# Second attention: means of squares as two float32r products of split squares, taken two steps later

### What is the reference?

```python
def _L1_attn_ref(hidden_states, Wq, Wk, Wv, Wo, g_weight):
    ...
    qf = taylor_exp(q)
    kf = taylor_exp(k)
    A_qk = jnp.einsum('bhnd,bhmd->bhnm', qf, kf)
    A_qk = jnp.tril(A_qk)
    y = jnp.einsum('bhnm,bhme->bhne', A_qk, v)
    rms = jax.lax.rsqrt(jnp.mean(y * y, axis=-1, keepdims=True) + RMS_EPS)
    y = y * rms * g_weight
    y = y.transpose(0, 2, 1, 3).reshape(b, l, NUM_HEADS * HEAD_DIM)
    return y @ Wo.T

x = x + _L0_attn_ref(_layernorm(x), L0_attn_Wq, L0_attn_Wk, L0_attn_Wv)
x = x + _L0_ffn_ref(_layernorm(x), ...)
x = x + _L1_attn_ref(_layernorm(x), ...)
x = x + _L1_ffn_ref(_layernorm(x), ...)
```

### What was edited?

`square_parts` is new on VectorE: it rounds the squares to float32r and subtracts that part to get the rest. `mean` becomes two accumulated float32r products, one for each part. The matrix of 1/64 is copied once by GpSimd into a float32r tile. `mean` moves from steps 3 and 8 to steps 4 and 10, `result_rstd` from 4 and 10 to 5 and 11, and `normalise` of chunk 0 from step 10 to step 0 of the next pair, that of chunk 1 from 4 to 5.

```diff
@@ -1122,7 +1122,10 @@
 
     tri, means = (spare[:, n // 2, n % 2, :] for n in range(2))
     v_sb = sb("v_sb", [P, KT, P])
+    means_r = sb("means_r", [P, P], F32R)
     y_square, log_mean, rstd = (work[:, CH * n:CH * (n + 1)] for n in range(3))
+    y_parts = sb("y_parts", [P, 2, CH], F32R)
+    s_yhi, s_ylo = sem("s_a_yhi"), sem("s_a_ylo")
 
     norm, next_norm = norms[2], norms[3]
     s_masks, s_g = sem("s_masks"), sem("s_g")
@@ -1167,6 +1170,7 @@
 
                 nc.gpsimd.memset(means[DV1 * h:DV1 * (h + 1), DV1 * h:DV1 * (h + 1)], 1.0 / DV1).then_inc(s_masks, 1)
                 pool.wait_ge(s_masks, 4 + h)
+            nc.gpsimd.tensor_scalar(means_r[:], means[:], 1.0, None, ALU.mult).then_inc(s_masks, 1)
             pool.wait_ge(s_w1, 16 * 5)
             nc.gpsimd.tensor_scalar(g_half[:], g_half[:], 0.5, None, ALU.mult).then_inc(s_g, 1)
 
@@ -1248,10 +1252,12 @@
 
             def mean(q):
 
-                pe.wait_ge(s_ysq, q + 1)
+                pe.wait_ge(s_ylo, q + 1)
                 if q:
                     pe.wait_ge(s_log, q)
-                nc.tensor.matmul(banks[3][:, :], means[:], y_square, start=True, stop=True).then_inc(s_mean, 1)
+                for n in range(2):
+                    mm = nc.tensor.matmul(banks[3][:, :], means_r[:], y_parts[:, n, :], start=(n == 0), stop=(n == 1))
+                mm.then_inc(s_mean, 1)
 
             def pair(g):
                 if g % GROUP_PAIRS == 0:
@@ -1267,7 +1273,7 @@
                         sums(g - 1, N + i - LAG)
                     if i == 1:
                         values(g, 1)
-                    if i == 3 and g:
+                    if i == 4 and g:
                         mean(2 * g - 1)
                     if i == 4 and g in EARLY_TASK:
                         pe.wait_ge(s_vcopy, 2 * g + 2)
@@ -1278,7 +1284,7 @@
                         consumed(EARLY_TASK[g])
                         project(0, 0, range(PAIRS), lambda t: banks[2][:, P * t:P * (t + 1)])
                         pe.wait_ge(s_added, 1)
-                    if i == 8:
+                    if i == 10:
                         mean(2 * g)
                     if i == 8 and g in LATE_TASK:
                         if g in EARLY_TASK:
@@ -1295,7 +1301,7 @@
                 if pairs[-1] == PAIRS - 1:
                     mm.then_inc(s_o, 1)
 
-            pe.wait_ge(s_masks, 5)
+            pe.wait_ge(s_masks, 6)
             pe.wait_ge(s_w1, 16 * 5)
             for g in range(2 * PAIRS):
                 if g == PAIRS + 1:
@@ -1329,7 +1335,7 @@
                 q = 2 * g + c
                 act.wait_ge(s_sum, N * g + LAST[c])
                 if q:
-                    act.wait_ge(s_mean, q)
+                    act.wait_ge(s_ylo, q)
                 nc.scalar.activation(y_square, banks[c][:, :], ACT.Square, scale=0.5).then_inc(s_ysq, 1)
 
             def result_rstd(q):
@@ -1359,7 +1365,7 @@
                         second_part(LATE_TASK[g - 1])
                     if i == 2 and g:
                         result_square(g - 1, 1)
-                    if i == 4 and g:
+                    if i == 5 and g:
                         result_rstd(2 * g - 1)
                     if i == 6 and g in EARLY_TASK:
                         perform(EARLY_TASK[g])
@@ -1367,7 +1373,7 @@
                         result_square(g, 0)
                     if i == 8 and g in EARLY_TASK:
                         second_part(EARLY_TASK[g])
-                    if i == 10:
+                    if i == 11:
                         result_rstd(2 * g)
                     if i == 10 and g in LATE_TASK:
                         perform(LATE_TASK[g])
@@ -1414,6 +1420,15 @@
                     mm = nc.vector.tensor_scalar(tile[:, :, q0:CH], tile[:, :, q0:CH], 1.0, None, ALU.add)
                 mm.then_inc(s_weight, 1)
 
+            def square_parts(g, c):
+                q = 2 * g + c
+                dve.wait_ge(s_ysq, q + 1)
+                if q:
+                    dve.wait_ge(s_mean, q)
+                nc.vector.tensor_copy(y_parts[:, 0, :], y_square).then_inc(s_yhi, 1)
+                dve.wait_ge(s_yhi, q + 1)
+                nc.vector.tensor_tensor(y_parts[:, 1, :], y_square, y_parts[:, 0, :].bitcast(F32), ALU.subtract).then_inc(s_ylo, 1)
+
             def normalise(g, c):
                 q = 2 * g + c
                 dve.wait_ge(s_rstd, q + 1)
@@ -1430,12 +1445,16 @@
             def pair(g):
                 copy_values(g, 0)
                 for i in range(N):
-                    if i == 4 and g:
+                    if i == 3 and g:
+                        square_parts(g - 1, 1)
+                    if i == 5 and g:
                         normalise(g - 1, 1)
                     if i == 6 and g in EARLY_TASK:
                         perform(EARLY_TASK[g])
-                    if i == 10:
-                        normalise(g, 0)
+                    if i == 0 and g:
+                        normalise(g - 1, 0)
+                    if i == 8:
+                        square_parts(g, 0)
                     if i == 11 and g in LATE_TASK:
                         perform(LATE_TASK[g])
                     weights(g, i)
@@ -1456,7 +1475,7 @@
                 tiles = x[:, KT * bt + 4 * r:KT * bt + 4 * r + 4, :]
                 nc.vector.tensor_tensor(tiles, bank[:, :].rearrange("p (t d) -> p t d", t=4), tiles, ALU.add).then_inc(s_added, 1)
 
-            dve.wait_ge(s_masks, 5)
+            dve.wait_ge(s_masks, 6)
             dve.wait_ge(s_g, 1)
             for g in range(PAIRS + 1):
                 pair(g)
@@ -1470,6 +1489,8 @@
             nc.vector.tensor_scalar(w_out, ints[:, 2, :], QSCALE * QSCALE, None, ALU.mult).then_inc(s_scaled, 1)
             for g in range(PAIRS + 1, 2 * PAIRS):
                 pair(g)
+            normalise(2 * PAIRS - 1, 0)
+            square_parts(2 * PAIRS - 1, 1)
             for c in range(2):
                 next_norm.vector_low(dve, c, norm_banks[c], x_ffn)
             normalise(2 * PAIRS - 1, 1)
```

### What did one profiled run look like?

The page is one execution under the profiler, slowest core; times in us unless marked ns, Lnnn a source line. Parts: engine busy times, 40 slices in busy tenths (PEclk is TensorE's granted clock), DMA queues, the critical chain, the costliest instruction groups (busy, mean ns, idle before and its releaser), DMA issues. The chain is left out here.

```text
span 966.1 us, 16244 instructions
## 1 busy us (share of the span) xinstructions
PE 910.5 (94%) x6172; PEld 422.8 (44%) x6172; DVE 652.4 (68%) x1130; ACT 590.7 (61%) x1022; POOL 86.0 (9%) x141
## 2 busy tenths in 40 slices
PE   5799999999999999989999998999999999999997
PEld 2122322232222322378887883433333733333486
DVE  6999889988999995456555566655555375555443
ACT  3078888878888888732243326667666366676531
POOL 1000000000000002013232320000100000000000
PEclk8589999999999999969998998999999999999999
DMA  1301001001100100021111571520440106000001
GB/s 55 39 2 30 12 17 25 2 2 23 19 2 2 35 2 2 1 91 49 50 34 33 88 98 26 73 33 1 66 66 1 33 18 80 2 1 1 1 1 44
DMA packets 33435, 28.05 MB, mean 29 GB/s; under 512 B 3856, under 2 KB 32976, under 8 KB 33360
## 3 DMA queue, kind: packets, MB, share of 16 engines
q1 hardware_dynamic: 29400, 23.42, 13.6%
q10 hardware_dynamic: 3960, 3.61, 2.4%
HBM read 9.52 MB, written 1.05 MB: 11 GB/s over the span
## 5 line engine op out<-in xcount | busy, mean ns | idle before, releaser
L740 DVE TENSOR_REDUCE tops<-pair 128x1 f32<-128x1024 f32 x256 | 304.8, 1220 | 34.5 <-PE pair L435 28.0
L626 ACT ACTIVATE probs<-bank 128x512 f32<-128x512 f32 x496 | 268.6, 594 | 66.7 <-PE bank L449 62.8
L1325 ACT ACTIVATE probs<-pair 128x1024 f32<-128x1024 f32 x192 | 151.0, 812 | 73.0 <-PE pair L1229 72.7
L449 PE MATMUL bank<-first_arena,k_op 59*128 59x512 bf16 x464 | 160.8, 387 | 12.6 <-DMA first_arena<-neg_t 8.0
L435 PE MATMUL pair<-k_op,first_arena 56*128 56x512 bf16 x480 | 167.1, 394 | 3.4 <-DMA first_arena<-parts 1.4
L458 PE MATMUL bank<-probs,v_op 128*32 128x256 f32 x2048 | 164.5, 393 | 2.1 <-ACT probs L626 0.4
L1245 PE MATMUL bank<-probs,v_sb 128*64 128x512 f32 (+3 forms) x768 | 165.5, 511 | 0.0
L955 PE MATMUL pair<-x_parts,w_parts 128*128 128x512 f32 x384 | 104.8, 424 | 5.9 <-DVE work L1035 4.5
L449 PEld LDWEIGHTS bank<-first_arena,k_op 59*128 59x128 bf16 x464 | 39.9, 93 | 142.9 <-ACT probs L626 113.2
L1414 DVE TENSOR_SCALAR probs<-probs 128x1024 f32<-128x1024 f32 (+3 forms) x160 | 84.7, 530 | 25.9 <-ACT probs L1325 25.1
L1005 ACT ACTIVATE work<-pair 128x512 f32<-128x512 f32 x64 | 37.8, 598 | 103.7 <-PE pair L955 100.3
(11 more groups left out here) (143 smaller groups left out, 795.4 us busy)
## 6 DMA issues: line engine op xcount, KB each, us to landing
second_arena<-parts SPq DMA_DIRECT2D x48, 128.0 KB, 4.5
first_arena<-parts SPq DMA_DIRECT2D x49, 64.0 KB
first_arena<-parts ACTq DMA_DIRECT2D x24, 128.0 KB, 4.7
first_arena<-parts SPq DMA_DIRECT2D x24, 128.0 KB, 4.3
w_up<-gate_w SPq DMA_DIRECT2D x16, 128.0 KB, 2.4
w_up<-up_w SPq DMA_DIRECT2D x16, 128.0 KB, 2.6
w_down<-down_w SPq DMA_DIRECT2D x16, 128.0 KB, 3.0
x<-x_in SPq DMA_DIRECT2D x4, 256.0 KB, 3.7
```

The costliest lines, as they stand in the source:

```text
L449: nc.tensor.matmul(score_bank(u, h), k_op[row_tile(h, KROWS), key:key + P], query_rows(u, h, KROWS), start=True, stop=True).then_inc(s_sc, 1)
L626: nc.scalar.activation(probs[:, 2 * (kt % 2) + h // 2, h % 2, :], score_bank(u, h), ACT.Exp, scale=SCALE0 / COPIES0).then_inc(s_exp, 1)
L740: nc.vector.tensor_reduce(tops[:, u, t, h:h + 1], pair_banks[n % 2][:, :, :], axis=AX.XY, op=ALU.max).then_inc(s_red, 1)
L1325: nc.scalar.activation(probs[:, i % 4, :, q0:CH], pair_banks[i % 2][:, :, q0:CH], ACT.Square, bias=1.0, scale=0.25).then_inc(s_square, 1)
```

### How fast was the old version?

| what | figure |
|---|---|
| median of 3 runs | 967.54 us (965.75 to 967.95) |
| the profiled execution, its own time | 968.24 us |
| its span in the trace | 966.1 us, mean granted TensorE clock 0.963 |
| TensorE busy over the span | 910.5 us (94%) |
| VectorE busy, ScalarE busy | 652.4 us (68%), 590.7 us (61%) |
| 870 to 910 us: TensorE, VectorE, ScalarE busy | 39.99, 22.77, 26.62 of 40 us, granted clock 1.00 |
| L1254, the means' matmul, float32 128x512 | 64 records for 32 products |
| L1340 logarithm, L1342 exponential (ScalarE) | 685 and 630 ns each |
| L1325, square of scores 128x1024 (ScalarE) | 1028 ns each |

### Did it help?

Slower: a run takes 0.66% more time than it did.

The kernel after the change takes 973.58 us, median of four runs (971.86 to 974.97), against 967.44 us (965.75 to 967.95): a ratio of 1.0066, with a 95% interval of 1.0042 to 1.0089. The change makes the kernel slower by about 6 us. The profiled execution took 971.86 us, its span is 969.7 us.

The account below looks back on a forecast made before the run. TensorE was taken to bound the second attention. Pairs at +5.2, +1.4 and -0.5 us, late builds -3.6, GpSimd's copy +0.4 and last mean -0.5 gave +2.4, 969.9 us, lowered to 969.3 for slack; range 960.5 to 973.

Parts of the forecast that it names:

- What bounds the stage: Second attention: TensorE sets the pace, busy 39.99 of 40 us; a float32 mean holds it for 0.97 us.
- What two products cost: Each of 32 means: two float32r products take 0.50 us, removing 0.47 us each, 15 us if nothing else waits.
- The late split: First mean of a pair: VectorE splits after copying values; TensorE waits about 1.15 us, reaching step 5 0.7 us later.
- ScalarE's hold in pairs without tasks: Eight pairs without early task: logarithm and exponential hold back the square for step 7's scores, 0.45 us more.
- the saving of the second mean: Second mean of a pair: it finds its parts ready and gives back 0.47 us.
- Pairs with an early task: Seven pairs with an early task: each +0.2 us, together +1.4 us.
- The late builds: Late builds: normalise no longer stands ahead of the rest that frees the bank, taking away waits of 3.6 us.
- The small terms: Ends of the stage: GpSimd's extra copy ahead of it costs about +0.4 us, the last mean gives -0.5.
- The sum: Whole kernel: terms together +2.4 us, 969.9 us, put a little lower at 969.3 for slack that may be missed.

### Why was the prediction right in direction and too low in size?

**The main cause.** The change makes TensorE's work cheaper and slows the kernel, because the first mean of each pair now waits for VectorE. Behind the mask of step 2 VectorE copies the values (0.68 us) and then splits the squares (0.42 + 0.69 us); TensorE is ready 0.92 us before the split is, in 15 of 16 pairs, while a mean in two products saves it only 0.40 us. With the split moved ahead of the copy, and nothing else changed, the kernel took 965.03 us instead of 973.58. With the split left out, both products reading one part, it took 958.14. The kernel before took 967.4 to 967.7.

**What bounds the stage: right.** The prediction took TensorE as the limit, with 0.97 us per float32 mean. With the calls at their new places and the float32 mean kept, the kernel took 969.92 us; with the same places, two float32r products and no split, 958.14. These 11.8 us are near 32 means at 0.40 us saved, 12.8 us.

**What two products cost: a little too small.** It took 0.50 us from a run of float32r products in the experts. Here two take 0.57 us, from their start to that of the scores behind them, so a mean saves 0.40 us and not 0.47. The Trainium skill (TensorE: Matmul & The Clock Gate, "Wait — 56ns, not 53.3ns?") gives 215.7 ns from start to start for back-to-back matmuls of 512 columns at 2.4 GHz; an estimate for two by it is 0.43 us. This trace's 0.57 is longer; the two stand between products of other weights and another type, and no run shows whether that is the reason.

**The late split: right, and the size nearly.** Forecast was a wait of 1.15 us in the first mean, measured 0.92. The cast took 0.42 us, not the 0.53 read from the experts (a mean of three, one of which took 0.73), and the scores of step 4 started about 0.03 us late in the pair. The subtraction took the 0.69 us forecast. From start to start the delay is somewhat more than the 0.92 us of idle time: the scores of step 5 start 0.64 us later in the pair than before (9.16 us from the pair's first values product instead of 8.52), where 0.7 was forecast. The Trainium skill (VectorE: DVE Perf Modes, "The perf-mode tier table") has `tensor_copy` of float32 in SBUF in the 2x mode and `tensor_tensor` in 1x; that the cast is the shorter of the two over the same 512 elements agrees with it.

**ScalarE's hold in pairs without tasks: right.** ScalarE's logarithm and exponential were to hold back a later square for 0.45 us; TensorE waits 0.41 us at the scores of step 7. The whole pair was forecast at +0.65 us and is +0.67 (18.67 to 19.34). That it is so near is partly luck: the late split was put about 0.05 us too dear and the saving of the second mean 0.07 us too large, and the two errors cancel. The hold remains when the split is gone (0.41 us, pair 18.35), so it belongs to the place of logarithm and exponential and not to VectorE. Pairs with an early task: +0.2 forecast, +0.2 measured in pairs 1, 2 and 10, +0.34 in pair 8.

**The late builds: the step that failed.** In four pairs, 0, 4, 5 and 9, the next pair's first product waited 0.9 us for the PSUM bank of a late build, because `normalise` stood ahead of VectorE's subtraction that frees it. With `normalise` moved, all four waits, 3.6 us, were to vanish at no price. They did vanish in pairs 4, 5 and 9, but 0.63 us stayed in pair 0. It is the same with the split ahead of the copy, and gone with the split left out or with the float32 mean at the new places, so it is VectorE's new work that holds the subtraction there. And pair 9 got no shorter, +0.22 us where -0.7 was forecast. At the start of this pair VectorE normalises input of the feed-forward stage and converts its weights, all ahead of the copy of the values, and that normalising waits for reciprocal roots that ScalarE now computes behind the moved logarithm and exponential. It starts 1.11 us into the pair instead of 0.16, the copy follows, and TensorE waits 2.24 us for it instead of 1.28. The first sums of pair 9 start 7.54 us into the pair instead of 6.58. So moving logarithm and exponential one step later had a price of about 1 us that the prediction put at nothing. These two pairs, 0.6 and 0.9 us, are most of what its sum lacks. The new places alone, with the old float32 mean, gave 969.92 us, 2.3 over the kernel before. But the trace of that kernel has 1.5 us of it in pair 9, at a granted clock of 0.93, where the trace of the change has 1.00, so the change as traced does not pay them.

**The small terms.** GpSimd's copy of the matrix lies on the path into the stage and cost 0.62 us; the 0.4 forecast came from no row. The last pair with all that follows it was put at +0.15 us and is +0.45.

**The sum.** The prediction's terms gave +2.4 us, and it then leaned lower, to 969.3, for slack that no run shows; the traces show +4.7 us for the stage. At one mean granted clock (0.968) the measured times differ by about 4.5 us. The medians differ by 6.1, and two of the four runs after had a mean clock of 0.961; whether the change has a part in that, no trace shows, as the one traced run after has a clock of 1.00 from 600 to 900 us, and the cause of these 1.5 us stays open. So the range ended at 973.0, 0.6 us below the median.

### What carries over to other kernels?

When a product is made cheaper by preparing its operand on another engine, the saving counts only if that engine reaches the preparation in time: list what stands ahead of it in its program order, and put it ahead of anything needed later. Here 0.68 us of a copy in front of the split decided over 8.6 us. A call that is moved to a later step also moves ahead of something else, so check the rare pairs (first, last, those with extra work) one by one: the common pair was forecast to 0.02 us, partly by errors that cancel, and two rare ones were missed by 0.6 and 0.9 us. And where an experiment loses time, look at the granted clock pair by pair before its loss is carried over to another kernel.

### What was not expected of the hardware?

- With the split kept and all calls at their old steps, TensorE waited 2.28 us in every pair with a first mean. In three pairs without tasks (3, 7 and 11) the granted clock stayed at 1.00; in four others with the same wait it was 0.92 or 0.86 over the pair. In pair 4 it was 0.73 and 0.70 over the 6 us behind the wait, and sums of 384 columns took 1.51 instead of 0.87 us. A mean of 0.7 over a stretch is a mix of the two levels, 1.2 and 2.4 GHz. The wait of pair 9 shows the same: with the change 2.24 us left the clock at 1.00, and with the float32 mean at the new places 2.26 us was followed by 3.5 us at 0.51. So the length of the wait alone did not decide it here. The Trainium skill (TensorE: Matmul & The Clock Gate, "What's actually happening") says that the throttled state is the default and that activity releases it; these rows agree in so far as each fall comes behind idle time.
- The same kernel of before took 962.46 to 962.76 us in four runs at a mean granted clock of 0.975 and 967 to 969 us at 0.963 to 0.968, so differences of 5 us between single runs say nothing here unless their clocks are alike.
- The cast of 128x512 squares to float32r took 0.42 us. The same shape cast in the experts, four times in the trace of the kernel before, has a median of 0.43 us and one of 0.73: the mean of 0.53 was that of three with the long one among them, so a mean of a few records misled where the median would not have.
